# A kernel of convolutional linear attention and a recurrent mixer: 1/std of x brought across the partitions as a row by way of DRAM, instead of normalizing transposed tokens and transposing them back

**Trace summary.** The page is one execution under the profiler, slowest core; times in us unless marked ns, Lnnn a source line. Parts: engine busy times, 40 slices in busy tenths (PEclk is TensorE's granted clock), DMA queues, the critical chain, the costliest instruction groups (busy, mean ns, idle before and its releaser), DMA issues. The chain is left out here.

```text
span 4871.9 us, 147190 instructions
## 1 busy us (share of the span) xinstructions
PE 4689.2 (96%) x38254; PEld 4401.2 (90%) x38254; DVE 4238.5 (87%) x13980; ACT 3898.1 (80%) x10332; POOL 3782.9 (78%) x5129
## 2 busy tenths in 40 slices
PE   7899999999999999999999999999988899999996
PEld 6799999999999999999999999999977899999996
DVE  7899999999999999999999999999976788888884
ACT  5688888888888888888888888888867677777774
POOL 5688888888888888888888888888866377777775
PEclk9999999999999999999999999999999899999998
DMA  2255555555555555555555555555548499999999
GB/s 59 87 150 151 150 145 145 149 146 149 145 149 145 148 146 147 146 147 146 147 147 147 147 147 147 147 148 150 150 117 245 147 271 274 274 274 267 267 270 217
DMA packets 1849192, 822.43 MB, mean 169 GB/s; under 512 B 1251680, under 2 KB 1776864, under 8 KB 1844576
## 3 DMA queue, kind: packets, MB, share of 16 engines
q1 hardware_dynamic: 1844704, 818.82, 63.4%
q10 hardware_dynamic: 4224, 1.05, 0.1%
HBM read 415.96 MB, written 269.48 MB: 141 GB/s over the span
## 5 line engine op out<-in xcount | busy, mean ns | idle before, releaser
L531 POOL TENSOR_TENSOR x_t<-x_t,y 128x512 f32<-128x512 f32 x512 | 777.6, 1544 | 292.8 <-ACT y L447 292.8
L447 ACT ACTIVATE y<-bank,zbias 128x128 f32<-128x128 f32 x2112 | 775.5, 367 | 258.2 <-PE bank L424 75.6
L424 PE MATMUL bank<-y,VT 128*128 128x128 f32 x4216 | 878.4, 290 | 0.8 <-ACT y L447 0.7
L406 PE MATMUL bank<-th_t,WzT 128*128 128x128 f32 x4224 | 822.4, 277 | 41.5 <-DVE th_t L482 41.1
L701 PEld LDWEIGHTS bank<-WqT,xh 128*128 128x128 f32 x4096 | 538.4, 192 | 245.3 <-issue 245.3
L482 DVE TENSOR_TENSOR th_t<-x_t,bank 128x512 f32<-128x512 f32 x528 | 545.8, 1034 | 169.6 <-PE bank L406 119.1
L406 PEld LDWEIGHTS bank<-th_t,WzT 128*128 128x128 f32 x4224 | 645.4, 194 | 45.9 <-issue 26.7
L850 ACT ACTIVATE onT<-bank,orstd 128x128 f32<-128x128 f32 x1920 | 547.3, 368 | 137.9 <-POOL orstd L942 137.4
L424 PEld LDWEIGHTS bank<-y,VT 128*128 128x128 f32 x4216 | 629.5, 188 | 9.8 <-ACT y L447 2.2
L832 ACT ACTIVATE thT<-bank,srstd 128x128 f32<-128x128 f32 x1920 | 547.3, 368 | 81.0 <-POOL srstd L923 51.5
L964 POOL TENSOR_TENSOR rstd<-veps,minus_half 128x4 f32<-128x4 f32 x512 | 530.8, 1037 | 76.4 <-POOL veps L960 1.9
(11 more groups left out here) (147 smaller groups left out, 11446.5 us busy)
## 6 DMA issues: line engine op xcount, KB each, us to landing
x_t<-x_scratch SPq DMA_DIRECT2D x34, 4096.0 KB, 15.1
xin<-in_x SPq DMA_DIRECT2D x512, 256.0 KB, 2.9
qin<-q_image SPq DMA_DIRECT2D x512, 256.0 KB, 2.7
x2in<-in_x SPq DMA_DIRECT2D x512, 256.0 KB, 2.9
out<-x_t SPq DMA_DIRECT2D x248, 512.0 KB, 7.6
x_scratch<-x1o SPq DMA_DIRECT2D x768, 128.0 KB, 2.1
x_scratch<-x1o SPq DMA_DIRECT2D x512, 64.0 KB, 1.8
r_t<-r_scratch SPq DMA_DIRECT2D x68, 64.0 KB, 2.0
```

What stands on the lines that cost most here:

```text
L406: i = pe.matmul(z_b[c][g % 2][:, u * CC:(u + 1) * CC], WzT[:], th_t[c][:, g % 2, u, :], start=(u == 0), stop=False, skip_group_check=True)
L424: pe.matmul(z_b[c][g % 2][:, u * CC:(u + 1) * CC], VT[:], last, start=False, stop=(u == GS - 1), skip_group_check=True).then_inc(pre_ps[c], 1)
L447: act.activation(y[c][:, g % RING, u, :], z_b[c][g % 2][:, u * CC:(u + 1) * CC], ACT.Sigmoid, bias=zbias[:]).then_inc(y_sb[c], 1)
L531: pool.tensor_tensor(dst, dst, y[c][:, g % RING, :, :].rearrange("p u q -> p q u"), ALU.add).then_inc(slot_free[c], 1)
```

**Old kernel.**

| what | before |
| --- | --- |
| time, median of 3 (lowest, highest) | 4872.94 us (4872.52, 4875.09) |
| profiled execution, its span | 4873.73 us, 4871.9 us |
| TensorE busy (matmul) | 4689.2 us, 96% |
| VectorE busy | 4238.5 us, 87% |
| ScalarE busy | 3898.1 us, 80% |
| GpSimd busy | 3782.9 us, 78% |
| `xhT<-xTs,rstd` (GpSimd, L949) | 532.4 us, 1040 ns of one |
| `x_t<-x_t,y` (GpSimd, L531, second phase) | 777.6 us, 1544 ns of one |
| `xin<-in_x`, 256 KB, issue to landing | 2.9 us, 512 of them |
| `x_scratch<-x1o`, 64 KB, issue to landing | 1.8 us |
| `x_scratch<-x1o`, 128 KB, issue to landing | 2.1 us |
| granted clock of TensorE | 0.99 |

**Reference program.**

```python
def _ln_c(v, eps=1e-6):                       # over the 128 channels of each token
    m = jnp.mean(v, axis=1, keepdims=True); s = jnp.var(v, axis=1, keepdims=True)
    return (v - m) / jnp.sqrt(s + eps)

def conv(x, w_qkv, w_out, b_out, g):          # x: (16, 128, 128, 128), n = 128 * 128 tokens an image
    q, k, v = split(einsum('bcxy,oc->boxy', x, w_qkv))        # 4 heads of 32
    q = softmax(q, axis=-2) * 32 ** -0.5      # over the 32 channels of a head
    k = softmax(k, axis=-1)                   # over the tokens of an image
    context = einsum('bhdn,bhen->bhde', k, v / n)
    out = einsum('bhde,bhdn->bhen', context, q)
    out = einsum('bcxy,oc->boxy', out, w_out) + b_out
    return layernorm_over_channels(out, 1e-5) * g

x = x + conv(_ln_c(x))
t = tokens(x)                                 # (16, 16384, 128)
x = image(t + ffn(layernorm(t)))              # ffn: batch norm of W t, then y_t = sigmoid(wx_t + V y_(t-1))
```

**Change tried.** 1/std (`rstd`, 128 tokens x 4) is stored to a row of 512 floats in DRAM and read back into all 128 partitions (`rows`). GpSimd multiplies x itself, as loaded, by it and writes `xh`; this stands in its step behind `srstd` and ahead of `qhT`. The multiplication to `xhT`, its transposition and ScalarE's copy to `xh` are gone. G takes the transposed x without 1/std (`xTs`); the factor 1/std goes into the transposed exp(K) by ScalarE's copy, now four with a scale, and the column of ones becomes 1/rstd, by a small reciprocal of VectorE. The transpositions of x and of exp(K) take every fourth token (`t::TL`), so that 1/std of a partition lies in one piece in the row. x's loads are issued 2 steps ahead instead of 4, the first 2 instead of 4 before the loop, and those of the row ahead of them. The sets of semaphores and the ones in `xhT` are changed to match and not shown.

```diff
@@ -173,10 +178,11 @@
         xin = sa("xin", [C, 4, CH])
         bn6 = sa("bn6", [C, TL, 6])
         mv = sa("mv", [C, 2, TL, 2])
-        rstd = sa("rstd", [C, 2, TL])
+        rstd = sa("rstd", [C, 4, TL])
+        rows = sa("rows", [C, 2, CH])
         w_mean = sa("w_mean", [C, 3])
-        xTs = sa("xTs", [C, 2, CH])
-        xhT = sa("xhT", [C, 4, TL, C + 1])
+
+        xTs = sa("xTs", [C, 4, TL, C + 1])
         xh = sa("xh", [C, 2, CH])
         nmax = sa("nmax", [C, 2])
         ncmax = sa("ncmax", [C, 1])
@@ -211,7 +217,7 @@
 
         xT_b, k_b, q_b, o_b, x1T_b = bank[1], bank[2], bank[3], bank[4], bank[5]
 
-        kx_b, oq_b = bank[6], bank[7]
+        ekT_b, oq_b = bank[6], bank[7]
 
         o_t, x1T_t = [o_b, k_b], [x1T_b, q_b]
 
@@ -585,9 +591,16 @@
             def image(b, steps, halves):
                 for s in range(steps):
                     S = Step(b, s)
-                    if S.has(-4):
-                        sp.wait_ge(xT_ps, S.upto(0))
-                        load_a1(*of(b, s + 4))
+                    if S.has(1):
+
+                        row = row_s[S.slot(1, 2)]
+                        sp.wait_ge(x_rstd, S.upto(1))
+                        settle(sp)
+                        if S.has(3):
+                            sp.wait_ge(xh_sb, S.upto(3))
+                            settle(sp)
+                        sp.dma_start(row.rearrange("(p t) -> p t", t=TL), rstd[:, S.slot(1, 4), :]).then_inc(
+                            row_st[S.slot(1, 2)], 16)
                     if S.has(A2 - 4):
                         sp.wait_ge(qh_sb, S.upto(A2 - 4))
                         settle(sp)
@@ -595,13 +608,22 @@
                             sp.wait_ge(o_ps, S.upto(A2))
                         settle(sp)
                         load_q(of(b, s - A2 + 4)[1])
+                    if S.has(1):
+                        sp.wait_ge(row_st[S.slot(1, 2)], 16 * S.in_slot(1, 2))
+                        settle(sp)
+                        sp.dma_start(rows[:, S.slot(1, 2), :], row.partition_broadcast(C)).then_inc(row_in[S.slot(1, 2)], 16)
+                    if S.has(-2):
+                        if S.has(2):
+                            sp.wait_ge(xh_sb, S.upto(2))
+                            settle(sp)
+                        load_a1(*of(b, s + 2))
                     if S.has(A2 + 1):
                         sp.wait_ge(x1_sb, S.upto(A2 + 1))
                         store_x1(halves[s >= D + 1], *of(b, s - A2 - 1))
                     if S.has(A2 - 3):
                         load_x2(*of(b, s - A2 + 3))
 
-            for i in range(4):
+            for i in range(2):
                 load_a1(0, i)
             image(0, NC, (0, 0))
             image(1, NC, (0, 0))
@@ -652,7 +674,7 @@
                     if S.has(1):
                         pe.wait_ge(xT_sb, S.upto(1))
                     for t in range(TL):
-                        i = pe.transpose(xT_b[:, tile(t)], xin[:, S.slot(0, 4), tile(t)], ident[:])
+                        i = pe.transpose(xT_b[:, tile(t)], xin[:, S.slot(0, 4), t::TL], ident[:])
                     i.then_inc(xT_ps, 1)
                 if S.has(A2):
                     pe.wait_ge(q_in[S.slot(A2, 4)], 16 * S.in_slot(A2, 4))
@@ -672,17 +694,18 @@
                     i.then_inc(on_ps, 1)
                 if S.has(4):
                     pe.wait_ge(g_res, S.upto(4))
+                    pe.wait_ge(x_std, S.upto(4))
                     pe.wait_ge(ekT_sb, S.upto(4))
                     for t in range(TL):
-                        i = pe.matmul(G, ekT[:, S.slot(4, 2), tile(t)], xhT[:, S.slot(4, 4), t, :], start=False, stop=False,
+                        i = pe.matmul(G, ekT[:, S.slot(4, 2), tile(t)], xTs[:, S.slot(4, 4), t, :], start=False, stop=False,
                                       skip_group_check=True)
                     i.then_inc(g_ps, 1)
                 if S.has(3):
                     pe.wait_ge(ek_sb, S.upto(3))
-                    if S.has(2):
-                        pe.wait_ge(xh_sb, S.upto(2))
-                    for t in range(TL):
-                        i = pe.transpose(kx_b[:, tile(t)], ek[:, S.slot(3, 2), tile(t)], ident[:])
+                    if S.has(4):
+                        pe.wait_ge(ekT_sb, S.upto(4))
+                    for t in range(TL):
+                        i = pe.transpose(ekT_b[:, tile(t)], ek[:, S.slot(3, 2), t::TL], ident[:])
                     i.then_inc(ekT_ps, 1)
                 if S.has(2):
                     pe.wait_ge(xh_sb, S.upto(2))
@@ -702,6 +725,8 @@
                     i.then_inc(q_ps, 1)
                 if S.has(4):
                     pe.wait_ge(q_nrm, S.upto(4))
+                    if S.has(5):
+                        pe.wait_ge(qh_sb, S.upto(5))
                     if S.has(A2 + 1):
                         pe.wait_ge(x1_sb, S.upto(A2 + 1))
                     for t in range(TL):
@@ -724,13 +749,6 @@
                         i = pe.matmul(gram, thT[:, S.slot(A2 + 4, 2), t, 0:C], thT[:, S.slot(A2 + 4, 2), t, :], start=False, stop=False,
                                       skip_group_check=True)
                     i.then_inc(gram_ps, 1)
-                if S.has(1):
-                    pe.wait_ge(ln, S.upto(1))
-                    if S.has(3):
-                        pe.wait_ge(ekT_sb, S.upto(3))
-                    for t in range(TL):
-                        i = pe.transpose(kx_b[:, tile(t)], xhT[:, S.slot(1, 4), t, 0:C], ident[:])
-                    i.then_inc(xh_ps, 1)
                 if S.at(3) or S.at(4) or S.at(5):
                     if S.has(2):
                         pe.wait_ge(q_sub, S.upto(2))
@@ -807,11 +825,6 @@
                 act.copy(d, bank[2][:, i * C:(i + 1) * C]).then_inc(wT_sb, 1)
 
             def step(S):
-                if S.has(2):
-                    act.wait_ge(xh_ps, S.upto(2))
-                    if S.has(4):
-                        act.wait_ge(q_ps, S.upto(4))
-                    act.copy(xh[:, S.slot(2, 2), :], kx_b[:]).then_inc(xh_sb, 1)
                 if S.at(4):
                     act.wait_ge(gT_ps, S.b)
                     act.copy(GT[:], q_b[:, 0:C]).then_inc(gT_sb, 1)
@@ -833,14 +846,18 @@
                     i.then_inc(thT_sb, 1)
                 if S.has(0):
                     act.wait_ge(x_bn, S.upto(0))
-                    if S.has(2):
-                        act.wait_ge(ln, S.upto(2))
-                    act.copy(xTs[:, S.slot(0, 2), :], xT_b[:]).then_inc(xT_sb, 1)
+                    if S.has(4):
+                        act.wait_ge(g_ps, S.upto(4))
+                    act.copy(xTs[:, S.slot(0, 4), :, 0:C], xT_b[:].rearrange("n (t c) -> n t c", c=C)).then_inc(xT_sb, 1)
                 if S.has(3):
                     act.wait_ge(ekT_ps, S.upto(3))
                     if S.has(5):
                         act.wait_ge(g_ps, S.upto(5))
-                    act.copy(ekT[:, S.slot(3, 2), :], kx_b[:]).then_inc(ekT_sb, 1)
+                    act.wait_ge(x_rstd, S.upto(3))
+                    for t in range(TL):
+                        i = act.activation(ekT[:, S.slot(3, 2), t * C:(t + 1) * C], ekT_b[:, t * C:(t + 1) * C], ACT.Copy,
+                                           scale=rstd[:, S.slot(3, 4), t:t + 1])
+                    i.then_inc(ekT_sb, 1)
                 if S.has(A2):
                     p = S.slot(A2, 2)
                     act.wait_ge(o_rstd, S.upto(A2))
@@ -921,6 +938,12 @@
                         pool.wait_ge(s_kept, S.upto(A2 + 5))
                     pool.wait_ge(s_var, S.upto(A2 + 3))
                     pool.tensor_tensor(srstd[:, p, :], veps[:, 2, :], minus_half[:], ALU.pow).then_inc(s_rstd, 1)
+                if S.has(2):
+                    pool.wait_ge(x_in[S.slot(2, 4)], 16 * S.in_slot(2, 4))
+                    if S.has(4):
+                        pool.wait_ge(q_ps, S.upto(4))
+                    pool.wait_ge(row_in[S.slot(2, 2)], 16 * S.in_slot(2, 2))
+                    pool.tensor_tensor(xh[:, S.slot(2, 2), :], xin[:, S.slot(2, 4), :], rows[:, S.slot(2, 2), :], ALU.mult).then_inc(xh_sb, 1)
                 if S.has(4):
                     pool.wait_ge(q_rec, S.upto(4))
                     if S.has(6):
@@ -940,14 +963,6 @@
                         pool.wait_ge(o_nrm, S.upto(A2 + 2))
                     pool.wait_ge(o_var, S.upto(A2))
                     pool.tensor_tensor(orstd[:, p, :], veps[:, 1, :], minus_half[:], ALU.pow).then_inc(o_rstd, 1)
-                if S.has(1):
-                    p = S.slot(1, 2)
-                    pool.wait_ge(x_rstd, S.upto(1))
-                    pool.wait_ge(xT_sb, S.upto(1))
-                    if S.has(5):
-                        pool.wait_ge(g_ps, S.upto(5))
-                    pool.tensor_tensor(xhT[:, S.slot(1, 4), :, 0:C], xTs[:, p, :].rearrange("n (t c) -> n t c", c=C),
-                                       rstd[:, p, :].unsqueeze(2).to_broadcast([C, TL, C]), ALU.mult).then_inc(ln, 1)
```

(20 more changed lines are left out.)

**Forecast.** TensorE bounded the kernel before; the change would close a ring through VectorE and GpSimd, 7.97 us a step against 7.05. The sum was 4873 + 430 - 18 = 5285 us, predicted as 5280, range 5170 to 5470.

**Effect.** Run time went up by 10.1%.

The changed kernel takes 5368.36 us, the median of 4 runs (5364.16 to 5369.78), against 4874.01 us (4872.52 to 4876.38) in the 4 runs of the kernel before: 1.1011 times as long, 95% interval 1.0998 to 1.1024. It is slower by 494 us. The ratios of the experiments are to the 4874.77 us (7 runs, 4871.48 to 4875.81) that the kernel before took beside them.

A forecast was written before the change was run, and what follows sets the result against it.

The forecast's parts named there:

- TensorE bound the kernel before: Phase 1, K product to K product: TensorE sets the 7.05 us step, busy 495.96 of 500 us.
- the transposition back was worth 0.44 us a step: TensorE, phase 1: removing the transposition back saves 0.44 us a step.
- The ring and its length: K through VectorE's smv, GpSimd's srstd and xh to the next K: 6.72 + 1.05 + 0.2 = 7.97 us, against 7.05.
- The handing over: From the end of GpSimd's new multiplication to the next K: some 0.2 us.
- The sum over the steps: Steps with both passes, 512 - 42 = 470: each 0.92 us longer, 430 us more.
- The first 42 steps, and the parts without the ring: Outside the steps with both passes: 42 x 0.44 = 18 us given back.
- The row's trip is off the path: Row's two DMAs, about 2 us store and 2.9 us load, against more than a step between 1/std and its use.
- The other side: Early statistics let GpSimd reach xh before K needs it: 512 x 0.44 = 225 us less, 4650 us; chance of faster 0.09.

**Why the prediction was right, and wrong on the first steps.**

**The main cause, stated outright.** K stands here for TensorE's product that makes K from xh, the normalized x. The change computes xh on GpSimd, in that engine's program order right behind srstd, 1/std of the second pass, which waits for VectorE's statistics smv; VectorE reaches smv only after its maximum over K of the same step. So K of one step waited for K of the step before through VectorE and GpSimd, a ring of 8.09 us, where TensorE's own work had set 7.05 (with the longer steps between images, the means are 8.14 and 7.13 us). Before, the same way led from K over srstd, the multiplication, the transposition back and ScalarE's copy to a K two steps on, and xh was ready 2.0 us before that K began. With that one multiplication moved ahead of the wait for smv, and all else as in the changed kernel, the time went from 5368.36 to 4795.95 us, under the 4874 of the kernel before.

**TensorE bound the kernel before, and the transposition back was worth 0.44 us a step.** Right as a reading of the profile (495.96 us busy in 500), and without use while the ring held: with four transpositions of x added again, the changed kernel took 5366.76 us, the same. As the saving of the whole change the 0.44 was too large, for the prediction put the new stride of the transpositions at nothing. The loads of x for them, four in a row, take 0.56 us instead of 0.47; first before, then after:

```profile
1503.77 0.47 PEld L655 LDWEIGHTS bank<-ident,xin 128*128 128x128 f32 x4
```

```profile
1510.98 0.56 PEld L677 LDWEIGHTS bank<-ident,xin 128*128 128x128 f32 x4
```

From such a group to the next one it is 0.48 us instead of 0.44 (medians), for x and for exp(K) alike, so 0.09 of the 0.44 goes back. With the multiplication moved ahead the fastest quarter of the steps take 6.71 us or less, K to K, which is 7.05 - 0.44 + 0.09; the mean went from 7.13 to 6.96, so that 0.17 of the 0.44 came through. What holds the slower steps there stays open.

**The ring and its length.** That the multiplication, placed behind the wait for smv, would tie one K to the next was the step that carried the sum, and it held. Forecast: 6.72 us from K to the start of the product, 1.05 for the product, 0.2 to the next K, together 7.97. The trace after has 6.77 (1507.24 to 1514.01), 1.26 and 0.06 (1515.27 to 1515.33), together 8.09. The product was sized by GpSimd's product to qhT, which has the same shape but reads its second operand as 16 values repeated 32 times each and takes 1048 ns; two full tiles took 1263. The handing over was taken too long by 0.14. The 6.77 has 0.10 that wasn't foreseen: K itself takes 1.12 us instead of 1.02 when TensorE had to wait for it (645 ns for each half against 595), so VectorE's maximum starts 1.16 after it instead of 1.06, with 0.05 saved elsewhere.

The Trainium skill, "GPSIMD Engine Reference", section 3.1, puts a tensor_tensor of two inputs at about 2.6 cycles an element, with 1.2 GHz for the engine; from this an estimate for 512 elements is 1.11 us, and the trace has 1.26 for two full tiles and 1.05 with the repeated operand. The two measured numbers lie on either side of it.

**The sum over the steps.** Forecast: 470 steps, each 0.92 us longer, 430 us. Measured: 3897.0 - 3414.3 = 482.7 us over 479 intervals, 1.01 each. The term that was mis-sized is the ring's length, by about 0.09 us a step (some 43 us), mostly the product; the count of steps adds the rest. The forecast of 5280 was 88 us short of the measured 5368, inside its range: some 50 us by these steps, and some 30 by the parts that were to give back 18 us and took 13 more.

**The first 42 steps, and the parts without the ring, were to give back 18 us.** This step failed. The first 42 steps took 10.5 us more (247.9 for 237.4), the part behind the last two-pass step 2.9 more. The row's trip through DRAM, which the prediction had put off the path for all steps, is on it in the first 42: store and load were taken for 2 and 2.9 us and have medians of 2.5 and 4.0 there, a step is mostly 5 to 6 us long, and GpSimd waits for rows 39 times, 64.3 us in all. With the two DMAs of the row left out (K and Q from x without 1/std), this part took 213.5 us, 34 less than after the change and 24 less than before it. The size of 34 is not firm, since this part took 247.9, 239.7 and 237.5 us in three kernels that all make the trip (as changed; with the multiplication ahead; with x's transpositions done twice). In the first of them TensorE's clock also fell a few times there (granted 0.98 over the first 240 us, against 1.00 in the other two); how much of the difference that is wasn't measured.

**The row's trip is off the path in the steps that have both passes.** Right: with its two DMAs left out, such a step stayed at 8.14 us.

**The other side.** The forecast's strongest way to a faster kernel was that GpSimd would reach the product before K needs it, for 4650 us. It didn't, since the product stood behind the wait for smv. Where it was put ahead of that wait, it did, and the time was 4795.95 us, 1.6% less than before (ratio 0.9841, interval 0.9824 to 0.9857) and 146 us above this bound, which counts 0.44 us of saving for each step.

**What to carry to other kernels.**

Before moving work to an engine that has time to spare, look at what that engine waits for just ahead of the new place: in program order the moved work inherits this wait. If that wait leads back to the consumer of the work, a ring closes, and where it is longer than the work of the busiest engine, its length is the new step time. Ask also over how many steps the ring runs: before the change it had two steps (14.1 us) to come round and time to spare, after it one. The length can be read from the trace of the kernel before: take the start of the consumer, follow the releasers to the place where the work will stand, and add its duration. In a page of the kernel after, such a ring shows as two or three engines with a large idle time each, whose releasers name each other; the cure to try first is the order within the engine.

**What the runs showed of the hardware.**

GpSimd's product of two 128x512 float32 tiles took 1263 ns; with the second operand repeated from 128x16 it took 1048 ns, and with strided operands in the second phase 1544 ns.

TensorE's load of a 128x128 float32 operand took 209 ns with every fourth element and 140 ns with neighbouring ones (medians, x's transpositions after and before, 1400 to 1900 us).

TensorE's clock fell in two kernels behind pauses of some 2 us. With GpSimd's multiplication done twice, TensorE stood for 2.16 us ahead of one K, after a pause of 2.49 us ahead of the one before, and the granted clock was 0.53 for the next 3.6 us, so near the lower level of 1.2 GHz, with K at 2.01 us instead of 1.12; then it was back at 1.00. In the changed kernel's two-pass steps, with pauses of about 1 us, it stayed at 1.00, but in its first 42 steps it fell too, after pauses of 1.67 and 1.90 us ahead of two K's in a row (the busy time of the stretch behind the second, the granted clock third from the end):

```profile
113.10 1.12 PE L714 MATMUL bank<-xh,WkT 128*128 128x512 f32 x2 [1.67 <-POOL xh L946]
...
119.39 1.23 PE L714 MATMUL bank<-xh,WkT 128*128 128x512 f32 x2 [1.90 <-POOL xh L946]
```

```profile
120.00:124.00 4.00, 4.00 (x21) 3.70 (x19) 2.32 (x5) 0.78 (x2) 1.74 (x4) 0.57 0.57 130
```

The length of the pause alone doesn't decide it: the K behind the 2.49 us ran at full speed, 1.12 us. The Trainium skill, "TensorE: Matmul & The Clock Gate", section "What's actually happening", has an idle array at 1.2 GHz, and the trace agrees in kind in two of these places (0.53 and 0.57 right after pauses). Such a fall lengthens a ring that contains a matrix product: doubling a product of 1.26 us cost 2.04 us a step.

A small store to DRAM can take longer than its median in the page, and a load that depends on it waits for all of it. One row's store of 2 KB was issued at 104.54 us in the first steps and the load that waits for it at 108.22, 3.7 us later, on a queue that does nothing else between them; the timeline, after:

```profile
104.54 0.32 SPq L602 DMA_DIRECT2D row_scratch<-rstd  x1
...
108.22 0.32 SPq L614 DMA_DIRECT2D rows<-row_scratch  x1
```

This store alone took 3.6 us from issue to landing, so the load followed it within about 0.1 us. The store's row for 104 to 108.5 us, and then the rows for 20 to 240 us, after (KB of each, median us to landing):

```profile
row_scratch<-rstd SPq DMA_DIRECT2D x1, 2.0 KB, 3.6
```

```profile
rows<-row_scratch SPq DMA_DIRECT2D x40, 256.0 KB, 4.0
...
row_scratch<-rstd SPq DMA_DIRECT2D x40, 2.0 KB, 2.5
```

The 40 stores of this part took 1.4 to 4.5 us; in the middle of the kernel (1400 to 1900 us) the median was 1.4. What makes one of them slow was not looked into.
